# A two-layer graph attention kernel: 256-column products for the first features, turned exponentials in the diagonal blocks, another order at the seam of the layers, and separate waits for two bias loads

### Which function is being tuned?

```python
def _gat_layer(h, adj, W, b):
    att = h @ h.T / sqrt(e)
    A = softmax(where(adj > 0, att, NEG), axis=1) * 0.5 + 0.5 * I
    nf1 = sum(adj[:, 0] != 0)            # rows d < nf1 become rows of I
    A = where(mask[:, None], 0.0, A);  A[d, d] = where(mask, 1.0, A[d, d])
    return relu(A @ (h @ W.T + b))
...
h = relu(layernorm(x))
x = x + gat(gat(h, adj, W0, b0), adj, W1, b1)
h = relu(layernorm(x))
a_hat = adj + I;  s = sum(a_hat, axis=1) ** -0.5
return x + (a_hat * s[:, None] * s[None, :]) @ h @ W.T + b
```

### What was edited?

Four things change. The first layer's feature products take W0's high and low parts side by side as one 256-column operand and add the remaining 128-column product to the first half; VectorE then adds the bias and the second half in two instructions. In the diagonal blocks with b > 0 the second unit computes only 256 of its 512 score columns; the rest are transposes of the exponentials of the first unit, which VectorE masks from `pTurn` in an instruction of its own. At the seam of the layers the order of epilogue, transposes and mixing is another, and the squares and sums for the norms of the last two blocks go from VectorE to ScalarE. The two biases have a semaphore each.

```diff
...
         w_in, _, o = place("w_in", [P, 3, P], F32, offset=o)
-        W0T_high, _, o = place("W0T_high", [P, P], F32R, offset=o)
-        W0T_low, _, o = place("W0T_low", [P, P], F32R, offset=o)
+        W0T_pair, _, o = place("W0T_pair", [P, 2, P], F32R, offset=o)
+        W0T_high, W0T_low = W0T_pair[:, 0, :], W0T_pair[:, 1, :]
+        W0T_split = W0T_pair[:, :, :].rearrange("p k d -> p (k d)")
         bias0, _, o = place("bias0", [P, P], F32, offset=o)
...
             if L == 0:
-                return pMisc[:, :] if grp == 0 else pS[:, 1, 0, :]
+                return pAcc[:, :, :] if grp == 0 else pS[:, 1, :, :]
             return (pAcc[:, 0, :], pAcc[:, 1, :], pAcc[:, 0, :], pMisc[:, :])[grp] if grp < 4 else (pTurn, pMisc)[grp % 2][:, :]
...
+        def shares(b, u):
+
+            return b > 0 and u == 2 * b + 1
+
         def chunk_of(k):
...
                 return ("B", "C", "H", "MN" if n == 4 else "M", "" if n == 4 else "N")[v] if v < 5 and (v < n) else ""
-            return ("BC", "MN")[v]
+            return ("", "BC")[v]
...
                     row, b = (bias0, b0) if k == 0 else (bias1, b1)
-                    sp.dma_start(row[:, :], b.rearrange("(a d) -> a d", a=1).broadcast_to([P, P])).then_inc(bias_loaded, 16)
+                    sp.dma_start(row[:, :], b.rearrange("(a d) -> a d", a=1).broadcast_to([P, P])).then_inc(bias_loaded[k // 3], 16)
                 if k in X_AFTER:
...
                     act.wait_ge(exp_turned[L], 2 * PAIR[g - 1] + 2)
-                nc.scalar.activation(expo, pS[:, g % 2, :, :], ACT.Exp, scale=SCALE).then_inc(exp_ready[L], 1)
+                b, u = SEQ[g]
+                cols = slice(0, BW)
+                if shares(b, u):
+                    act.wait_ge(diag_turned[L], b)
+                    cols = slice(BW // 2, BW)
+                nc.scalar.activation(expo[:, :, cols], pS[:, g % 2, :, cols], ACT.Exp, scale=SCALE).then_inc(exp_ready[L], 1)
+
+            def norms(b):
+                act.wait_ge(epi_step[0], b * EPI[0] + 4)
+                for t in range(RT):
+                    last = nc.scalar.activation(square_of(b)[:, t, :], mixed[:, t, 0:E], ACT.Square,
+                                                accum_out=norm[:, RT * b + t:RT * b + t + 1])
+                last.then_inc(epi_step[0], 2)
...
                         cast_adj(k)
+                norms(NB - 2)
                 high_of_h1(NB - 2)
...
             first()
+            norms(NB - 1)
             high_of_h1(NB - 1)
...
                 dve.wait_ge(feat_made[L], grp + 1)
+                if L == 0:
+                    tiles = feat[:, RT * grp:RT * (grp + 1), 0:E].rearrange("p (k t) d -> p k t d", k=2)
+                    made = feat_bank(L, grp).rearrange("p k (t w d) -> p k t w d", t=2, w=2)
+                    nc.vector.tensor_tensor(tiles, made[:, :, :, 0, :],
+                                            bias0[:, :].rearrange("p (a c d) -> p a c d", a=1, c=1).broadcast_to([P, 2, 2, P]),
+                                            ALU.add).then_inc(feat_half, 1)
+                    dve.wait_ge(feat_half, grp + 1)
+                    nc.vector.tensor_tensor(tiles, made[:, :, :, 1, :], tiles, ALU.add).then_inc(feat_ready[L], 1)
+                    return
                 row = bias0 if L == 0 else bias1
...
             x_normal(1)
-            dve.wait_ge(bias_loaded, 32)
+            dve.wait_ge(bias_loaded[0], 16)
             dve.wait_ge(feat_ones, 1)
...
                 wait(dve, prob_used[L], g)
+                if shares(b, u):
+                    dve.wait_ge(diag_turned[L], b)
+                    nc.vector.tensor_tensor(halves(weights)[:, :, 0, :], pTurn[:, :].rearrange("p (a i) -> p a i", a=2),
+                                            adj_unit(b, u)[:, :, 0, :], ALU.mult)
+                    nc.vector.tensor_tensor(halves(weights)[:, :, 1, :], halves(expo)[:, :, 1, :], adj_unit(b, u)[:, :, 1, :],
+                                            ALU.mult).then_inc(prob_ready[L], 1)
+                    return
                 nc.vector.tensor_tensor(halves(weights), halves(expo), adj_unit(b, u), ALU.mult).then_inc(prob_ready[L], 1)
...
             last = NB - 1
+            dve.wait_ge(prob_used[0], len(SEQ))
+            for letter in "ABC":
+                first_post(last, letter)
             low_of_h1(last - 1)
-            dve.wait_ge(prob_used[0], len(SEQ))
-            for letter in "ABCMN":
-                first_post(last, letter)
             dve.wait_ge(epi_step[0], NB * EPI[0])
+            dve.wait_ge(bias_loaded[1], 16)
             nc.vector.tensor_reduce(largest[:, :], norm[:, :], AX_X, ALU.max).then_inc(norm_top, 1)
...
                     cols = slice((RT * grp + t) * P, (RT * grp + t + 1) * P)
+                    if L == 0:
+                        dst = feat_bank(L, grp)[:, t // 2, t % 2 * 2 * P:(t % 2 * 2 + 2) * P]
+                        nc.tensor.matmul(dst, high[:, cols], W0T_split, start=(t % 2 == 0), stop=False, skip_group_check=True)
+                        mm = nc.tensor.matmul(dst[:, 0:P], low[:, cols], W0T_high[:, :], start=False, stop=(t % 2 == 1),
+                                              skip_group_check=True)
+                        continue
                     mm = product3(feat_bank(L, grp)[:, t * P:(t + 1) * P], high[:, cols], low[:, cols],
...
-            def unit_scores(b, u):
-                rows = slice(b * BW, (b + 1) * BW)
+            def unit_scores(b, u, half=False):
+                rows = slice(b * BW + half * BW // 2, (b + 1) * BW)
                 for h in range(2):
                     cols = slice((2 * u + h) * P, (2 * u + h + 1) * P)
-                    mm = product3(pS[:, u % 2, h, :], high[:, cols], low[:, cols], high[:, rows], low[:, rows])
+                    mm = product3(pS[:, u % 2, h, half * BW // 2:BW], high[:, cols], low[:, cols], high[:, rows], low[:, rows])
                 return mm
+
+            def turn_diag(L, g):
+
+                b, u = SEQ[g]
+                pe.wait_ge(exp_ready[L], g + 1)
+                wait(pe, turned_ready[L], 2 * PAIRS_BEFORE[b])
+                for h in range(2):
+                    for hh in range(2):
+                        mm = nc.tensor.transpose(pTurn[:, (2 * h + hh) * P:(2 * h + hh + 1) * P],
+                                                 prob[:, 0, hh, (2 + h) * P:(3 + h) * P], ident[:, :])
+                mm.then_inc(diag_turned[L], 1)
...
                     pe.wait_ge(tiny_ready[0], 1)
-                unit_scores(b, u).then_inc(scores_ready[L], 3 if L == 1 and g == 2 else 1)
+                unit_scores(b, u, shares(b, u)).then_inc(scores_ready[L], 3 if L == 1 and g == 2 else 1)
...
                         scores(0, g + 1)
+                        if shares(*SEQ[g + 1]):
+                            turn_diag(0, g)
                     if g - 1 in PAIR:
...
                         first_scores(0)
+                    mix(0, b, u, 1, g, 2 * b)
+                    if g == len(SEQ) - 1:
                         turn_h1(NB - 2)
-                    mix(0, b, u, 1, g, 2 * b)
                     if 0 < b < NB - 1 and v == 1:
...
                         scores(1, g + 1)
+                        if shares(*SEQ[g + 1]):
+                            turn_diag(1, g)
                     if g - 1 in PAIR:
...
```

More of the change, by code:

```diff
@@ L169, in each @@
             return [sem(f"{name}{k}") for k in range(count)]
-        x_loaded, w_loaded, bias_loaded, col0_loaded = each("x_loaded", NJ // RT), sem("w_loaded"), sem("bias_loaded"), sem("col0_loaded")
+        feat_half = sem("feat_half")
+        x_loaded, w_loaded, bias_loaded, col0_loaded = each("x_loaded", NJ // RT), sem("w_loaded"), each("bias_loaded", 2), sem("col0_loaded")
         zeroed, consts_ready, node_ready = sem("zeroed"), sem("consts_ready"), sem("node_ready")
@@ L190, in build @@
         early_scores = sem("early_scores")
+        diag_turned = each("diag_turned", 2)
         norm_top, norm_turned, norm_row, range_known = sem("norm_top"), sem("norm_turned"), sem("norm_row"), sem("range_known")
```

### Where does the old version spend its time?

One profiled execution on the slowest core, in us unless ns is written; L12 is line 12 of the kernel. 1 busy time (PEld: TensorE's weight loads), 2 busy tenths in 40 slices (PEclk: granted clock), 3 DMA queues, 4 the chain that ended last, 5 costly groups with the idle time before them and its releaser, 6 DMA issues.

```text
span 937.7 us, 16951 instructions
## 1 busy us (share of the span) xinstructions
PE 924.5 (99%) x6736; PEld 856.2 (91%) x6736; DVE 575.4 (61%) x1143; ACT 404.9 (43%) x728; POOL 71.2 (8%) x73
## 2 busy tenths in 40 slices
PE   6999999999999999999999999999999999999998
PEld 6999999999999999989999999999999999888886
DVE  4666565566565666685555765665766678765543
ACT  5656566565565556412111121211212122786664
POOL 3455100000000000005100000000000000000000
PEclk9999999999999999999999999999999999999999
DMA  8999999999999798500000000000000000301000
GB/s 223 231 246 239 223 222 247 214 208 232 230 199 243 202 238 208 99 1 1 1 5 12 13 1 1 12 13 12 12 1 12 24 12 28 107 26 34 23 12 25
DMA packets 110419, 95.94 MB, mean 102 GB/s; under 512 B 72704, under 2 KB 83712, under 8 KB 110336
## 3 DMA queue, kind: packets, MB, share of 16 engines
q1 hardware_dynamic: 109824, 94.60, 41.9%
q0 software_dynamic: 80, 0.02, 0.1%
q10 hardware_dynamic: 432, 0.20, 0.1%
HBM read 73.81 MB, written 4.19 MB: 83 GB/s over the span
## 4 chain that ended last, share of the span: by engine, by line
PE 95%; DMA 1%; DVE 1%; issue 1%; ACT 1%; SPq 1%; POOL 0%; DVEq 0%; ACTq 0%; POOLq 0%
PE pAcc L1344 27%; PE pMisc L1427 21%; PE pTurn L1414 10%; PE pS L1251 7%; PE pS L1249 7%; PE pS L1250 7%; PE pS L1452 6%; PE pS L1451 6%; PE pMisc L1436 1%; DMA chunk<-in_adj_dram 1%; DVE prob L1080 1%; DMA bias<-in_L_gnn_b_dram 0%; SPq L472 0%; DMA x_in<-in_x_dram 0%; PE pS L1263 0%
## 5 line engine op out<-in xcount | busy, mean ns | idle before, releaser
L694 ACT ACTIVATE prob<-pS 128x1024 f32<-128x1024 f32 x144 | 147.4, 1024 | 426.0 <-PE pTurn L1414 376.6
L1344 PE MATMUL pAcc<-feat,prob 128*128 128x129 f32 x2304 | 284.5, 277 | 3.9 <-DVE prob L1080 3.7
L1344 PEld LDWEIGHTS pAcc<-feat,prob 128*128 128x128 f32 x2304 | 270.2, 193 | 10.3 <-DVE prob L1080 10.2
L1080 DVE TENSOR_TENSOR prob<-prob,adjT 128x1024 f32<-128x1024 f32 x144 | 176.9, 1228 | 70.0 <-ACT prob L694 44.6
L1414 PE MATMUL pTurn<-ident,prob 128*128 128x128 f32 x896 | 134.4, 273 | 0.0
L1249 PE MATMUL pS<-high 128*128 128x512 f32 x288 | 125.4, 435 | 0.5 <-DVE low L796 0.5
L1427 PE MATMUL pMisc<-feat,turned_prob 128*128 128x129 f32 x896 | 118.4, 275 | 0.0
L1427 PEld LDWEIGHTS pMisc<-feat,turned_prob 128*128 128x128 f32 x896 | 113.1, 191 | 4.7 <-DVE tiny_row L855 0.2
L1251 PE MATMUL pS<-high,low 128*128 128x512 f32 x288 | 113.5, 394 | 0.0
L1250 PE MATMUL pS<-low,high 128*128 128x512 f32 x288 | 112.6, 391 | 0.0
L1414 PEld LDWEIGHTS pTurn<-ident,prob 128*128 128x128 f32 x896 | 106.0, 142 | 1.9
(11 more groups left out here) (165 smaller groups left out, 765.1 us busy)
## 6 DMA issues: line engine op xcount, KB each, us to landing
chunk<-in_adj_dram SPq DMA_DIRECT2D x124, 512.0 KB, 4.9
x_in<-in_x_dram SPq DMA_DIRECT2D x8, 256.0 KB, 4.3
x_block<-in_x_dram SPq DMA_DIRECT2D x8, 256.0 KB, 2.7
x_scratch<-mixed SPq DMA_DIRECT2D x8, 256.0 KB, 2.2
x<-x_scratch SPq DMA_DIRECT2D x8, 256.0 KB, 5.3
adjT<-nat SPq DMA_TRANSPOSE x124, 4.2
out_dram<-res SPq DMA_DIRECT2D x7, 256.0 KB, 2.1
chunk<-in_adj_dram SPq DMA_DIRECT2D x6, 256.0 KB, 4.9
```

The source lines that it names most:

```text
L694: nc.scalar.activation(expo, pS[:, g % 2, :, :], ACT.Exp, scale=SCALE).then_inc(exp_ready[L], 1)
L1080: nc.vector.tensor_tensor(halves(weights), halves(expo), adj_unit(b, u), ALU.mult).then_inc(prob_ready[L], 1)
L1344: mm = nc.tensor.matmul(pAcc[:, t // 2, (t % 2) * W:(t % 2 + 1) * W], prob[:, buf, h, t * P:(t + 1) * P], feat[:, 2 * u + h, :], start=(fi ...
```

### What were the times without the change?

| what | value |
|---|---|
| time, median of 3 runs | 938.61 us (938.3 to 938.65) |
| profiled execution, its own time | 939.57 us |
| its span in the profile | 937.7 us |
| PE (TensorE matmul) busy | 924.5 us, 99% |
| DVE (VectorE) busy | 575.4 us, 61% |
| ACT (ScalarE) busy | 404.9 us, 43% |
| share of the chain of work that ended last on PE | 95% |
| mean granted TensorE clock | 0.998 of full speed |

### What was predicted before the run?

TensorE was taken to bound the kernel wherever the change acts. Features 2.9, diagonal blocks 2.1, start 1.0 and seam 0.8 us sum to 6.8 us; 1.6 us given back leaves 5.2 us: 933.4 us, range 930.0 to 937.2 us.

### Did it help?

Run time went down by 0.53%.

The changed kernel takes 933.68 us (median of 5 runs, 933.48 to 934.27) against 938.61 us before (938.24 to 939.09, 5 runs): 4.93 us less, a ratio of 0.9947 with a 95% interval from 0.9936 to 0.9957. The profiled execution took 933.63 us, its span is 931.8 us.

The account below looks back on a forecast made before the run.

Parts of the forecast that it names:

- Size of a 256-column product: On TensorE: no row has such a product, so half of a 512-column product's 0.23 us was estimated, 0.115 us.
- The way to slower: 256-column products cost 0.22 us: features win nothing, diagonal blocks lose 5.3 us, kernel takes 942.1 us; chance of slower 0.06.
- Features, 2.9 us: First layer's features: each tile takes 0.225 us instead of 0.33 us, over 28 tiles on the path, 2.9 us less.
- Diagonal blocks, 2.1 us: 14 blocks in both layers: TensorE nets 0.25 us each, the two-piece mask leaves 0.15 us of it, 2.1 us less.
- Start, 1.0 us: Kernel start: first features await only the first bias and the mask no longer queues behind them, 1.0 us less.
- Given back to the adjacency stream, 1.6 us: First row block: DMA engines 97% busy, so 1.6 of the 3.9 us won before its end is given back.
- Seam between the layers, 0.8 us: Between layers: last mask loses the epilogue ahead, waiting mixing starts earlier, turning and norms take a share back; 0.8 us less.

### Why the prediction came out near, and where its steps failed

**The main cause** is less work for TensorE, which is 99% busy, in two places. The first layer's feature products need two products for each tile, and with them two loads of weights, where there were three; and in the diagonal blocks four transposes cost less than the half of the score square that they replace. With the old feature products put back, the changed kernel took 936.35 us instead of 933.68 us, 2.67 us of the 4.93 us. (The new ones alone, added to the kernel before, shortened the profiled span by 2.0 us, but the time by 0.37 us only, with an interval that holds none; 1.4 us more than in the kernel before lay outside the span there.) The turned exponentials in 12 of the 14 blocks alone gave 1.3 us on the kernel before, and the trace of the changed kernel shows 1.3 us from the start of the second layer to its last block (its mixings start 4.62 us early there and 5.93 us early at the end) and 0.6 us in the first. The bias wait gave 0.7 us alone, with an interval that holds none. At the seam the new order gave nothing: 17.70 us in both kernels.

**Size of a 256-column product.** No row of the trace before had one; half a 512-column product, 0.115 us, was assumed. It measures 0.12 us in the score squares and 0.225 us together with a 128-column product: the sum was right. The forecast gave no reason why a 128-column product should take 0.11 us, nearly as much as 256 columns. The traces show one. Old and new feature products stream the same 384 columns for a tile (three times 128, or 256 and 128), so the saving is not in the columns. Each product comes with its own load of weights, and in both kernels these loads start 0.11 or 0.12 us apart: three to a tile are 0.33 us, two are 0.225 us. Behind a 256-column product the 128-column one needs only 0.05 to 0.06 us before the next starts (34.40 to 34.45 us). So the load of weights sets the pace of the short products; that is read from the traces, and no run tried it alone. The Trainium skill, TensorE: Matmul & The Clock Gate, section Back-to-back issue gap, gives N / 2.4 + 2.5 ns at full clock for a product by itself, and says that at small N this leaves out the load of weights. The trace agrees: 0.23 and 0.12 us at 512 and 256 columns are within 0.02 us of the formula, and at 128 columns, where it gives 0.056 us, the 0.11 us measured is the pace of the loads. The way to slower, in which 256 columns cost 0.22 us, fell with the 0.12 us.

**Features, 2.9 us.** The forecast had 0.42 us for each of seven groups of four tiles. The trace shows that at the mixings of units (0, 5), (0, 7), (0, 9) and (0, 11), and 2.67 us in the time when they are put back: right within 0.3 us.

**Diagonal blocks, 2.1 us.** In 14 blocks four transposes replace half of six products. The forecast let TensorE win 0.25 us and the two-piece mask take 0.1 us back. Traced: 0.24 us at the first mixing, 0.06 us back at the second, because VectorE's two pieces begin 0.60 us apart and end after 1.28 us where one piece took 1.22 us. Some 0.18 us stayed in nearly every block, 1.9 us in all in the trace: right in mechanism and near in size. On the kernel before, 12 of the blocks gave 1.3 us in the time, two thirds of what 0.17 us a block would make.

**Start, 1.0 us.** Only the first bias is awaited before the first features. The first mixing is 1.04 us earlier (18.86 to 17.82 us), but that pair of traces flatters it. Three traces with the old wait and the old features have the first mixing at 18.48 to 18.86 us, four with the split wait at 17.82 to 18.28 us, 0.7 us earlier on average (the old wait with the new features stands at 19.61 us), and alone the split wait gave 0.7 us. So this term was some 0.3 us too large. In the changed kernel VectorE adds the first features at 14.69 us, not 16.98 us, and the mask then waits 0.45 us for its adjacency tile (timeline: start us, us, engine, line).

```profile
14.69 0.68 DVE L826 TENSOR_TENSOR feat<-pAcc,bias 128x512 f32<-128x512 f32 x1
...
16.28 0.63 PE L1287 MATMUL pS<-high 128*128 128x512 f32 x1
...
16.54 1.22 DVE L1117 TENSOR_TENSOR prob<-prob,adjT 128x1024 f32<-128x1024 f32 x1 [0.45 <-DMA adjT<-nat_first]
16.71 0.63 PE L1288 MATMUL pS<-low,high 128*128 128x512 f32 x1
```

**Given back to the adjacency stream, 1.6 us.** This step was mis-sized. The stream does stop the kernel: in the changed kernel a mask waited 1.22 us for a DMA transpose at 90 us, and the features of that group brought nothing (the mixings went from 3.16 to 3.12 us early). Not all of that is the stream: this mask took 2.23 us instead of 1.23 us. While it ran, GpSimd added features up. Four other masks of row block 0 in this trace run beside such an addition and are longer too, 1.48 to 2.00 us, but nothing waited for them; that the addition slows the mask is a reading of the trace that no run tried.

```profile
90.00 2.51 POOL L592 TENSOR_TENSOR feat_total<-feat_total,feat 128x512 f32<-128x512 f32 x2
...
91.36 2.23 DVE L1117 TENSOR_TENSOR prob<-prob,adjT 128x1024 f32<-128x1024 f32 x1 [1.22 <-DMA adjT<-nat]
```

By the end of row block 0 the mixings start 4.0 us earlier (unit (1, 4), 129.12 to 125.12 us), or 3.1 us after the 0.9 us by which the traced execution of before was slower than its median. Of the 3.9 us forecast for features and start, 0.8 us were missing there; 0.3 us of these are the start's, so some 0.5 us were given back, not 1.6 us. A DMA share near 1 (0.97 before, 1.01 after, at 246 and 242 GB/s) was read as a near limit. But in the chain of the kernel before, the chunk of 6.36 us at 111.43 us stands behind two casts of ScalarE (each an instruction and a read of its sum), and these behind an exponential that had waited for TensorE:

```profile
106.14 1.03 ACT L694 ACTIVATE prob<-pS 128x1024 f32<-128x1024 f32 x1 [3.90 <-PE pTurn L1414]
107.06 1.05 ACT L656 ACTIVATE nat<-chunk 128x1024 uint8<-128x1024 f32 x1
```

So the stream waits for TensorE too, and faster products let it run earlier. That is read from the trace; no run tried it alone. The stretch from 60 to 100 us of the changed kernel (PE, PEld, DVE, ACT, POOL, granted clock, DMA share, GB/s):

```profile
60.00:100.00 40.00, 39.79 (x319) 38.04 (x318) 29.13 (x60) 24.55 (x57) 18.68 (x19) 1.00 1.01 242
```

**Seam between the layers, 0.8 us.** This step failed. The forecast counted the wait of the last mixing, which did start 1.4 us earlier (4.62 us early before it, 6.04 us early at it), as part of the path. The path is another one: epilogue of block 6, its norms, epilogue of block 7, then the low half and the norms on which the largest norm and the second layer wait. Before, VectorE ran it almost without a gap. The change moved the last mask to its front and the norms to ScalarE, where VectorE waits 1.51 us for them. The stretch from the mixing of unit (7, 14) to the first mixing of layer two is 17.70 us in both kernels. With three of block 6's four squares left out it was 17.00 us, so this chain does set it. The new order has a use of its own: in the last block the mask reads `pTurn`, so the transposes of block 6, which go to the same bank, must come behind it.

**The sum.** Forecast -5.2 us (933.4 us), measured -4.93 us (933.68 us). The nearness is in part luck, since errors offset each other: some 1.1 us too much given to the stream stands against 0.8 us too much expected of the seam, 0.3 us of the start and 0.2 us of the diagonal blocks. The stream's share rests on a correction of 0.9 us for one trace and is no finer than a few tenths.

### What carries over to other kernels?

Where one engine is 99% busy, count what it issues by measured pace: here the loads of weights as well as the columns, since the same 384 columns took 0.33 us in three products and 0.225 us in two. Then look at the next instruction that waits for each shortened stretch: here the mask let through 0.18 of 0.24 us. An early start of one piece, such as the last mixing, is worth nothing until the chain that ends the stage is named; follow it back from what the next stage waits for, through all engines. And a busy share of the DMA engines near one did not say by itself that the stream was the bound: check who releases the next load, here a cast on ScalarE.

### What did the hardware show that was not expected?

TensorE's clock took part in the start. In the kernel before, TensorE was nearly idle from 16 to 18 us, and the granted clock was 0.64 and 0.50 of full speed in the next two stretches, so the first mixing ran partly at 1.2 GHz instead of 2.4 GHz (stretches: busy us of PE, PEld, DVE, ACT, POOL, then the granted clock, DMA share, GB/s):

```profile
16.00:18.00 2.00, 0.05 (x1) 0.00 (x0) 1.02 (x2) 0.00 (x0) 0.00 (x0) 1.00 0.64 114
18.00:20.00 2.00, 1.14 (x5) 1.15 (x6) 1.97 (x7) 1.11 (x2) 0.00 (x0) 0.64 0.92 250
20.00:22.00 2.00, 2.00 (x11) 2.00 (x10) 1.12 (x8) 1.75 (x6) 0.73 (x1) 0.50 1.07 278
```

In the changed kernel it was nearly idle from 12 to 14 us and the clock was 0.50 from 16 to 18 us (same columns):

```profile
12.00:14.00 2.00, 0.28 (x3) 0.13 (x2) 0.84 (x7) 2.00 (x5) 1.01 (x1) 1.00 1.17 337
16.00:18.00 2.00, 1.94 (x6) 1.02 (x5) 1.55 (x3) 0.26 (x2) 0.00 (x0) 0.50 0.71 172
```

A 512-column product then took 0.43 us (16.28 to 16.71 us) instead of 0.23 us. The Trainium skill, TensorE: Matmul & The Clock Gate, section What's actually happening, describes a gate that halves the clock after idle time; the rows agree, in both kernels.

The time outside the profiled span was 1.8 us for six kernels and 3.2 us for two, which differ from the others by a few instructions. It was larger than several of the effects looked for, and its cause stays open.
